# A two-layer image mixer with experts: inverse roots of the first group on ScalarE, the last expert pair summed by TensorE, all orders re-set

## The chip, the cores and the metric

The kernel runs on one core of a Trainium2 chip. The core has five engines, each with its own in-order stream of instructions: TensorE (PE in the profile, with its weight loads shown apart as PEld), VectorE (DVE), ScalarE (ACT), GpSimd (POOL) and SyncE (SP), which here only starts transfers. They wait for one another by semaphores. Time is microseconds of device time for one execution. The kernel before took 530.72 us (median of 3 runs, 529.05 to 530.82).

## The reference

The input is 32 images of 16x16 positions with 64 channels. Two layers follow one another, each with a mixer and a mixture of experts, both with a residual:

```python
x = x + L0_conv(ln(x, 1e-6))      # state-space mixer
t = x + L0_ffn(ln(x, 1e-5))       # 8 experts, top 2 of a softmax
x = t + L1_conv(ln(t, 1e-6))      # divisive normalisation
t = x + L1_ffn(ln(x, 1e-5))       # 8 experts, softmax of the top 2

# L0_conv: u @ W_in -> V, B, C, dt;  dt = softplus(dt + bias)
KV = einsum('bls,blhp->bhsp', B, V * (dt * -exp(A_log)))
y = einsum('bls,bhsp->blhp', C, KV) + V * D
y = ((y - mean) / sqrt(var + 1e-5) * gamma + beta) @ W_out
# L1_conv: per position, Pk = grouped sum of x*x, Ps = 3x3 sum of x*x
x * (1 / sqrt(Pk + Ps + beta + 1e-6)) * gamma_outside + beta_outside
# both ffn: sum over experts of w_e * (gelu(x @ W1 + b1) @ W2 + b2)
```

Layer 0's experts have 128 hidden units, layer 1's 256. ln is the usual normalisation over the 64 channels.

## The kernel before

The 32 images are cut into 8 groups of 4 images, 1024 tokens each, kept as 8 tiles of 128 tokens. Each group goes through four stages: "ab" (LN a, the layer 0 mixer, its own normalisation y-LN, the residual, LN b, the gate), the experts of layer 0, "cd" (LN c, the divisive normalisation with 3x3 taps, LN d, the gate), and the experts of layer 1. The stages of different groups overlap: while TensorE runs the experts of one group, the other engines prepare the stages ab and cd of later ones.

An expert is worked in slots of two products each. TensorE makes hP (line 847, 8 products), ScalarE applies Gelu into H (line 684), and four slots later TensorE makes yP (line 866). VectorE scales yP by the gate weight of each token (line 1199): the first pair of experts straight into an accumulator ACC, the later pairs into YW, which GpSimd adds to ACC (line 550). Layer 0 has 8 slots, layer 1 has 16. At the end of the experts TensorE folds the two halves of ACC into a token-major tile sC (`final`, lines 872 to 880), once for each half of the tokens, VectorE adds the residual (line 1213), and after layer 1 GpSimd issues one transfer of 256 KB to the output (line 557). Gate weights go from VectorE (wgt) through a transposition on TensorE (line 727) and an evacuation on ScalarE (line 594) to a scratch in DRAM and from there, spread over partitions, to WB (lines 430 and 440, on SP).

Inverse roots of the normalisations are made by GpSimd: `variance` scales the sums (line 489) and raises to the power −0.5 (line 492); y-LN has its scaling on VectorE (line 1103) and its power on GpSimd (line 515). ScalarE makes the squares (line 579), evacuates transposes (line 583) and projections (line 606), the softplus for decay (lines 612, 614) and the gate's exp (line 588). Gelu is in one function table of ScalarE, exp and ln in another, and changing between them is an instruction of its own (ACT_TABLE_LOAD at lines 573 and 684). turn_a and turn_b are the transposes of LN a's and LN b's results (line 705), turn_c those of LN c's (line 805). LN results are split in two 16-bit parts, xsplit.

The order on every engine is set by hand. Each stage is a set of named steps, and each engine has a table that gives the slot of every step, counted from the stage's start (`PE_AT`, `ACT_AT`, `DVE_AT`, `POOL_AT`, `SP_AT`; the start itself from AB_SHIFT and CD_SHIFT, lines 91 to 105). `walk` (line 113) goes through all half slots in order and lays down, for an engine, its expert slot and then the steps that fall on it. An engine thus meets the work of several groups interleaved. Groups 0 and 1 have no experts of an earlier group beside their first steps; groups 6 and 7 no ab stage of a later one.

## Time and profile before

| | |
|---|---|
| runs | 530.72, 529.05, 530.82 us |
| profiled execution | 529.8 us, of which the span of instructions is 528.0 us |
| granted TensorE clock, mean | 0.963 of full speed |
| TensorE busy | 459.3 us, 87% of the span |
| VectorE busy | 397.6 us, 75% |
| ScalarE busy | 364.4 us, 69% |
| GpSimd busy | 254.4 us, 48% |
| chain that ended last | TensorE 57%, VectorE 15%, ScalarE 11%, issue 8%, GpSimd 6% |

Busy is time in which the engine executed an instruction. The chain that ended last is followed back from the last instruction to whatever released each step. In a timeline row the first number is the start, the second the duration, then the engine, the source line, the operation, the tile written and the tiles read with their shapes, how many instructions are taken together, and in brackets how long the engine had been idle and which instruction ended that. A duration of several matmuls taken together is from the first one's start to the last one's end.

### The profile page before, as it was taken

To read this page: it belongs to the slowest core of one execution; us is meant where nothing else is said; L and a number is where in the kernel's file an instruction comes from. 1 tells how busy PE (TensorE), PEld (TensorE's weight loads), DVE (VectorE), ACT (ScalarE), POOL (GpSimd) and SP (SyncE) were. 2 spreads that over 40 slices of the span, in tenths; PEclk is the share of its full clock that TensorE was granted. 3 is DMA by queue.
4 is the path that set the end of the run, shared out by engine and by line. 5 is a ranking of instruction groups with operands and counts; after the bars stand their busy time and mean duration, and the time that the engine had idled before them with its cause. 6 is when DMAs were issued, how large, how long until landed. Compare 5 with 4: busy or idle time off the path is not lost.

```text
span 528.0 us, 12523 instructions
## 1 busy us (share of the span) xinstructions
PE 459.3 (87%) x4978; PEld 242.0 (46%) x4978; DVE 397.6 (75%) x832; ACT 364.4 (69%) x445; POOL 254.4 (48%) x217
## 2 busy tenths in 40 slices
PE   0557948954999999999999999999999999899995
PEld 0443534433465445544654455545544444345342
DVE  6766586897889888988898888887968576666332
ACT  2235538444788987998689959896879687786751
POOL 3320463382447373936392648444754453435224
PEclk9999977965999999999999999999999999999999
DMA  7000702500581047302840085006600760240150
GB/s 261 21 2 4 180 1 71 113 2 1 121 185 40 2 98 181 89 1 65 187 117 1 24 190 121 15 4 163 160 23 0 165 160 21 65 100 21 51 128 24
DMA packets 17305, 42.03 MB, mean 80 GB/s; under 512 B 2656, under 2 KB 7904, under 8 KB 17120
## 3 DMA queue, kind: packets, MB, share of 16 engines
q1 hardware_dynamic: 16608, 39.13, 30.5%
q0 software_dynamic: 640, 2.10, 1.3%
...
## 4 chain that ended last, share of the span: by engine, by line
PE 57%; DVE 15%; ACT 11%; issue 8%; POOL 6%; DMA 1%; POOLq 0%; SPq 0%; DVEq 0%; ACTq 0%
PE hP L847 22%; PE yP L866 21%; PE sA L698 7%; PE sC L698 4%; ACT H L684 3%; ACT L684 3%; ACT L573 2%; POOL ACC L550 2%; PE sA L705 1%; POOL stat_n L515 1%; DVE nacc L1155 1%; POOL stat_b L492 1%; DVE YW L1199 1%; DMA WB<-w_scratch 1%; PE sA L756 1%
## 5 line engine op out<-in xcount | busy, mean ns | idle before, releaser
L684 ACT ACTIVATE H<-hP,K 128x1024 f32<-128x1024 f32 x192 | 210.8, 1114 | 58.5 <-PE hP L847 56.3
L847 PE MATMUL hP<-xT,w 128*64 128x512 f16 x1536 | 204.4, 389 | 8.1 <-ACT H L684 8.1
L866 PE MATMUL yP<-H,w 128*64 128x512 f32 x768 | 197.5, 594 | 1.5 <-DVE YW L1199 0.8
L550 POOL TENSOR_TENSOR ACC<-ACC,YW 128x512 f32<-128x512 f32 x96 | 131.9, 1385 | 137.9 <-DVE YW L1199 137.4
L847 PEld LDWEIGHTS hP<-xT,w 128*64 128x64 f16 x1536 | 85.8, 112 | 119.4 <-issue 60.1
L1199 DVE SCALAR_TENSOR_TENSOR YW<-yP,K,WB 128x512 f32<-128x512 f32 x96 | 71.3, 746 | 35.7 <-PE yP L866 28.4
L866 PEld LDWEIGHTS yP<-H,w 128*64 128x64 f32 x768 | 51.8, 137 | 30.1 <-issue 7.0
L1155 DVE SCALAR_TENSOR_TENSOR nacc<-PAD,K,nacc 128x528 f32<-128x528 f32 x56 | 45.5, 812 | 1.4
L515 POOL TENSOR_TENSOR stat_n<-stat_n,neg_half 128x8 f32<-128x8 f32 x8 | 13.7, 1710 | 38.4 <-DVE stat_n L1103 38.4
L1199 DVE SCALAR_TENSOR_TENSOR ACC<-yP,K,WB 128x512 f32<-128x512 f32 x32 | 23.2, 744 | 11.5 <-DMA WB<-w_scratch 7.3
L573 ACT ACT_TABLE_LOAD x21 | 26.9, 1283 | 3.4 <-DVE nacc L1155 3.0
L698 PEld LDWEIGHTS sC<-fold,ACC 128*64 128x64 f32 x512 | 21.2, 145 | 17.7 <-issue 13.2
L684 ACT ACT_TABLE_LOAD x22 | 28.2, 1283 | 0.4
L619 ACT ACTIVATE ysq<-sA 128x512 f32<-128x512 f32 x15 | 9.0, 597 | 23.9 <-PE sA L698 23.6
L698 PE MATMUL sC<-fold,ACC 128*64 128x64 f32 x512 | 21.9, 231 | 3.9 <-POOL ACC L550 2.8
L698 PE MATMUL sA<-win,xTa 128*64 128x152 f16 x236 | 14.6, 268 | 11.3 <-ACT xTa L583 8.1
L579 ACT ACTIVATE xsq<-xcen 128x512 f32<-128x512 f32 x24 | 15.1, 628 | 11.7 <-DVE xcen L958 11.7
L489 POOL TENSOR_SCALAR stat_a<-stat_a 128x8 f32<-128x8 f32 x8 | 1.6, 201 | 38.4 <-DVE stat_a L963 38.4
L606 ACT ACTIVATE proj<-sA 128x456 f32<-128x456 f32 (+1 forms) x22 | 11.1, 505 | 12.5 <-PE sA L698 12.5
L698 PEld LDWEIGHTS sA<-win,xTa 128*64 128x64 f16 x236 | 11.0, 131 | 15.4 <-ACT xTa L583 11.0
L533 POOL TENSOR_TENSOR zT<-nacc,xg 128x512 f32<-128x512 f32 x8 | 10.2, 1271 | 15.3 <-ACT nacc L655 15.3
L1213 DVE TENSOR_TENSOR X<-sC,X 128x256 f32<-128x256 f32 x32 | 13.4, 418 | 3.5 <-PE sC L698 3.3
...
## 6 DMA issues: line engine op xcount, KB each, us to landing
WB<-w_scratch SPq DMA_DIRECT2D x128, 256.0 KB, 5.4
X<-in_x SPq DMA_DIRECT2D x8, 256.0 KB, 5.9
out<-X POOLq DMA_DIRECT2D x8, 256.0 KB, 3.0
...
w_scratch<-wTs SPq DMA_DIRECT2D x16, 32.0 KB, 2.1
...
```

The source lines that it names most:

```text
L515: pool.tensor_tensor(stat["n"][:, 3, :], stat["n"][:, 2, :], neg_half[:, :], ALU.pow)\
L550: pool.tensor_tensor(ACC[ACC_OF[m]][:, cols], ACC[ACC_OF[m]][:, cols], YW[:, u % 4, :], ALU.add).then_inc(summed, 1)
L573: act.preload_act_table_set(EXP_LN)
L579: nc.scalar.activation(d["q"][:, :, :], d["c"][:, :, :], ACT.Square).then_inc(ln_s[L].sem, 1)
L606: nc.scalar.activation(proj[:, tiles, 0:PROJ], a_bank(k, g)[:, 0:cols].rearrange("p (t n) -> p t n", n=PROJ), ACT.Copy, scale=1.0 / WS).th ...
L684: nc.scalar.activation(H[:, s % RING, :], hP[s % 2][:, :], ACT.Gelu, bias=b1[l][:, e * ch + c:e * ch + c + 1], scale=1.0 / WS)\
L698: mm = nc.tensor.matmul(ps[b * C:(b + 1) * C], weights[:, b * C:(b + 1) * C], rhs, start=start, stop=stop)
L847: mm = nc.tensor.matmul(hP[s % 2][b * C:(b + 1) * C, hf * HALF:(hf + 1) * HALF], w1[l][:, sp, w, b * C:(b + 1) * C], xT[l][g % 2][:, hf * ...
L866: mm = nc.tensor.matmul(yP[hf][a * C:(a + 1) * C, :], w2[l][:, (2 * j + a) * ch + c, :], H[:, (2 * ch * j + 2 * c + a) % RING, hf * HALF:( ...
L1155: v.scalar_tensor_tensor(out=nacc[:, 0:rows, :], in0=PAD[:, i:i + rows, j:j + SIDE], scalar=taps[:, 3 * i + j:3 * i + j + 1], in1=nacc[:, ...
L1199: v.scalar_tensor_tensor(out=dst, in0=yP[hf][:, :], scalar=b2[l][:, j:j + 1], in1=WB[l][:, j, cols], op0=ALU.add, op1=ALU.mult).then_inc(s ...
L1213: v.tensor_tensor(dst[g % 2][:, t4, :], ps, res[g % len(res)][:, t4, :], ALU.add).then_inc(fin, 1)
```

## The change

Four things change:

- For group 0 alone, the inverse roots of LN a, of y-LN and of LN b are made by ScalarE as exp(−0.5 ln(scale · sum + eps)), two instructions of 128x8 each (`first_rstd` and the new step `y_sums`). GpSimd's scalings and powers for them, and VectorE's scaling for y-LN, are left out. Two columns of constants hold the eps.
- In the last experts (layer 1, group 7) GpSimd no longer adds the last pair. TensorE folds ACC and that pair's YW into the same sC, one after the other, accumulating: 16 products for each half instead of 8.
- The last group's output leaves in two halves of 128 KB, issued by SP after each half's residual, instead of one transfer of 256 KB issued by GpSimd.
- All five tables, the store's slot and the shifts of the stages have other numbers, so the order changes in every group. Table loads on ScalarE go from 44 to 34: decay and the exp of both gates now stand together.

```diff
-    ab=dict(turn_a=4, proj0=6.5, proj1=8, proj2=8.5, state=20.5, mixer=22.5, y0=23.5, y1=24.5, y_sums=25.5,
-           mix_out=27, turn_b=34.5, gate=38, send=43),
-    cd=dict(turn_c=13, pool0=15, turn_u=23, turn_d=28, gate=29, send=34),
+    ab=dict(turn_a=4, proj0=7, proj1=7.5, proj2=9.5, state=20, mixer=21, y0=22, y1=23, y_sums=24, mix_out=26.5,
+           turn_b=35, gate=38.5, send=42),
+    cd=dict(turn_c=15, pool0=16, turn_u=23, turn_d=28, gate=29.5, send=35.5),
...
-CD_SHIFT = (0, 0, 0, 0, 0, 0, 0, -4)
+CD_SHIFT = (0, 0, 0, 0, 0, 0, 0, -6)
...
+            g = GROUPS - 1
+            for half in range(2):
+                m2 = slice(2 * half, 2 * half + 2)
+                sp.wait_ge(fin, 2 * POS[(1, g)] + half + 1)
+                sp.dma_start(grouped(od, g)[:, m2], tiled(X4[g % 2])[:, m2]).then_inc(last_stored, 16)
...
                 if k == "sums_a":
-                    variance("a", g)
+                    if g >= 1:
+                        variance("a", g)
...
-                elif k == "sums_b":
+                elif k == "sums_b" and g >= 1:
                     variance("b", g)
...
-                if unit and unit[0] >= 1 and unit[2] == CHUNKS[l] - 1:
+                if unit and 1 <= unit[0] < PAIRS - (m == ORDER[-1]) and unit[2] == CHUNKS[l] - 1:
...
+            def first_rstd(L):
+
+                d, st = LN[L], stat[L]
+                act.wait_ge(ln_v[L].sem, ln_v[L].at(0, 3))
+                act.wait_ge(zeroed, 7)
+                exp_ln_tables()
+                nc.scalar.activation(st[:, 2, :], st[:, 1, :], ACT.Ln, bias=eps_ab[:, "ab".index(L):"ab".index(L) + 1],
+                                     scale=1.0 / d["w"]).then_inc(ln_p[L].sem, 1)
+                act.wait_ge(ln_p[L].sem, ln_p[L].at(0, 1))
+                nc.scalar.activation(st[:, 3, :], st[:, 2, :], ACT.Exp, scale=-0.5).then_inc(ln_p[L].sem, 1)
...
+                elif k == "y_sums" and g == 0:
+                    act.wait_ge(ysm.sem, ysm.at(g))
+                    exp_ln_tables()
+                    nc.scalar.activation(stat["n"][:, 2, :], sA[:, 0:T], ACT.Ln, bias=eps_ab[:, 1:2],
+                                         scale=1.0 / INNER).then_inc(yvar.sem, 1)
...
-                pe.wait_ge(summed, sums_until(8 * POS[m] + 6 + half))
+                last = m == ORDER[-1]
+                if last:
+                    u = 8 * POS[m] + 2 * (PAIRS - 1) + half
+                    pe.wait_ge(summed, sums_until(u - 2))
+                    pe.wait_ge(scaled, u + 1)
...
-                    mm = product(sC[:, t * C:(t + 1) * C], ACC[ACC_OF[m]][:, col:col + P], fold[:, :])
+                    mm = product(sC[:, t * C:(t + 1) * C], ACC[ACC_OF[m]][:, col:col + P], fold[:, :], stop=not last)
+                    if last:
+                        mm = product(sC[:, t * C:(t + 1) * C], YW[:, u % 4, t * P:(t + 1) * P], fold[:, :], start=False)
```

ScalarE in the first two groups, from the y-LN of group 0 on; before (yT and ysq belong to y-LN, the suffix _b to LN b, xTa is turn_a's result for group 1, proj its projections):

```order
L620 ACTIVATE yT<-yP 128x512
L579 ACTIVATE xsq_b<-xcen_b 128x512
L583 ACTIVATE xTa<-sA 128x1024
L606 ACTIVATE proj<-sA 128x3x152 x2
L606 ACTIVATE proj<-sA 128x2x152
L579 ACTIVATE xsq<-xcen 128x512
L583 ACTIVATE xT_0<-sA 128x1024
```

The same place now:

```order
L653 ACTIVATE yT<-yP 128x512
L627 ACTIVATE stat_n<-sA,eps_ab 128x8
L630 ACTIVATE stat_n<-stat_n 128x8
L605 ACTIVATE xTa<-sA 128x1024
L590 ACTIVATE xsq_b<-xcen_b 128x512
L639 ACTIVATE proj<-sA 128x3x152
L598 ACTIVATE stat_b<-stat_b,eps_ab 128x8
L601 ACTIVATE stat_b<-stat_b 128x8
L639 ACTIVATE proj<-sA 128x3x152
L639 ACTIVATE proj<-sA 128x2x152
L605 ACTIVATE xT_0<-sA 128x1024
```

The roots have come in; xTa has moved ahead of the squares of LN b, and the squares of the next LN a (xsq) are gone from here to a later place.

TensorE at the start of group 1's layer 0 experts, before (wgt is the transposition of the gate weights, xnrm turn_c, Vs the mixer state of the next group):

```order
L698 MATMUL sA<-gw0,xT0_1 64x8 x32
L847 MATMUL hP0<-xT0_1,w1_0 64x512 x8
L847 MATMUL hP1<-xT0_1,w1_0 64x512 x8
L727 MATMUL sA<-ident32,wgt0 64x128
L847 MATMUL hP0<-xT0_1,w1_0 64x512 x8
L805 MATMUL sC<-ident32,xnrm2 128x128 x4
L847 MATMUL hP1<-xT0_1,w1_0 64x512 x8
L756 MATMUL sA<-Vs,proj 32x128 x8
```

The same place now:

```order
L731 MATMUL sA<-gw0,xT0_1 64x8 x32
L880 MATMUL hP0<-xT0_1,w1_0 64x512 x8
L880 MATMUL hP1<-xT0_1,w1_0 64x512 x8
L880 MATMUL hP0<-xT0_1,w1_0 64x512 x8
L760 MATMUL sA<-ident32,wgt0 64x128
L880 MATMUL hP1<-xT0_1,w1_0 64x512 x8
L789 MATMUL sA<-Vs,proj 32x128 x8
L880 MATMUL hP0<-xT0_1,w1_0 64x512 x8
L899 MATMUL yP0<-H,w2_0 64x512 x2
L838 MATMUL sC<-ident32,xnrm2 128x128 x4
```

One more hP stands ahead of the gate weights, and turn_c has moved behind the first yP.

GpSimd in a steady group, before (ACC1 belongs to layer 1; X2b is the residual plus a bias for cd):

```order
L492 TENSOR_TENSOR stat_b<-stat_b,neg_half 128x8
L550 TENSOR_TENSOR ACC1<-ACC1,YW 128x512 x3
L489 TENSOR_SCALAR stat_c<-stat_c 128x8
L492 TENSOR_TENSOR stat_c<-stat_c,neg_half 128x8
L489 TENSOR_SCALAR stat_a<-stat_a 128x8
L492 TENSOR_TENSOR stat_a<-stat_a,neg_half 128x8
L550 TENSOR_TENSOR ACC1<-ACC1,YW 128x512
L497 TENSOR_TENSOR xsplit<-xcen,xsplit 128x8x64
L550 TENSOR_TENSOR ACC1<-ACC1,YW 128x512 x2
```

The same place now:

```order
L500 TENSOR_TENSOR stat_b<-stat_b,neg_half 128x8
L559 TENSOR_TENSOR ACC1<-ACC1,YW 128x512 x2
L497 TENSOR_SCALAR stat_c<-stat_c 128x8
L500 TENSOR_TENSOR stat_c<-stat_c,neg_half 128x8
L538 TENSOR_TENSOR X2b<-X2_1,K 128x512
L497 TENSOR_SCALAR stat_a<-stat_a 128x8
L500 TENSOR_TENSOR stat_a<-stat_a,neg_half 128x8
L559 TENSOR_TENSOR ACC1<-ACC1,YW 128x512 x2
L505 TENSOR_TENSOR xsplit<-xcen,xsplit 128x8x64
```

The roots of LN c and LN a and the X2b addition now stand ahead of both adds of the third pair; before, one of these was done first, and X2b stood behind the adds of the fourth pair, which follow xsplit in both.

## Rows read from the trace of the kernel before

**Rows 1.** Busy time by stretch: PE, PEld, DVE, ACT, POOL; PEclk; DMA share; GB/s.

```profile
78.00:129.50 51.50, 34.58 (x430) 20.62 (x429) 40.55 (x92) 27.88 (x41) 23.21 (x19) 0.73 0.21 48
175.00:390.00 215.00, 210.54 (x2374) 108.63 (x2368) 183.39 (x381) 176.36 (x215) 124.46 (x100) 1.00 0.37 88
390.00:516.00 126.00, 119.10 (x1060) 56.04 (x1062) 76.70 (x157) 94.29 (x101) 50.50 (x42) 1.00 0.31 75
```

**Rows 2.** LN a of group 0: VectorE's timeline; ScalarE's row by shape.

```profile
8.70 0.69 DVE L979 TENSOR_TENSOR xcen<-xcen,stat_a 128x512 f32<-128x512 f32 x1 [2.08 <-POOL stat_a L492]
...
L566 ACT ACTIVATE expa<-K 128x8 f32<-128x8 f32 x1 | 0.2, 209 | 2.0 <-DMA K<-in_consts 2.0
```

**Rows 3.** y-LN of group 0: timelines of TensorE and GpSimd.

```profile
30.73 1.98 PE L698 MATMUL yP<-wout_g,yT 128*64 128x64 f32 x32
...
31.18 1.65 POOL L515 TENSOR_TENSOR stat_n<-stat_n,neg_half 128x8 f32<-128x8 f32 x1 [7.51 <-DVE stat_n L1103]
```

**Rows 4.** TensorE's timeline, 37 to 50 us.

```profile
37.54 0.97 PE L698 MATMUL sA<-win,xTa 128*64 128x152 f16 x12 [3.98 <-ACT xTa L583]
...
42.01 1.06 PE L705 MATMUL sA<-ident,xsplit_b 128*64 128x128 f16 x16 [0.52 <-ACT proj L606]
...
49.86 0.27 PE L727 MATMUL sA<-ident,wgt 128*64 128x128 f32 x1 [1.10 <-DVE wgt L1043]
```

**Rows 5.** Group 1 before its gate: timelines of GpSimd and TensorE.

```profile
64.58 8.31 POOL L550 TENSOR_TENSOR ACC<-ACC,YW 128x512 f32<-128x512 f32 x6
...
71.03 0.58 PE L698 MATMUL sA<-win,xTa 128*64 128x152 f16 x12 [2.73 <-ACT xTa L583]
...
76.96 1.07 PE L705 MATMUL sA<-ident,xsplit_b 128*64 128x128 f16 x16 [2.30 <-DVE xsplit_b L986]
```

**Rows 6.** Gates of groups 1 and 2: TensorE's timeline.

```profile
85.28 0.27 PE L727 MATMUL sA<-ident,wgt 128*64 128x128 f32 x1 [1.97 <-DVE wgt L1043]
85.48 1.26 PE L847 MATMUL hP<-xT,w 128*64 128x512 f16 x8
87.15 1.09 PE L805 MATMUL sC<-ident,xnrm 128*128 128x128 f32 x4 [0.41 <-DVE xnrm L974]
...
129.64 0.39 PE L727 MATMUL sC<-ident,wgt 128*64 128x128 f32 x1 [4.28 <-DVE wgt L1043]
```

**Rows 7.** Steady part: TensorE's waits in 175 to 390 (total, times, longest); timelines.

```profile
PE hP L847 <- ACT H L684: 4.3, 8, 0.9
...
229.97 1.28 ACT L573 ACT_TABLE_LOAD   x1
...
248.09 2.71 POOL L550 TENSOR_TENSOR ACC<-ACC,YW 128x512 f32<-128x512 f32 x2
...
253.86 0.64 PE L698 MATMUL sC<-fold,ACC 128*64 128x64 f32 x16
```

**Rows 8.** Tail: TensorE's waits in 390 to 516 (total, times, longest).

```profile
PE hP L847 <- ACT H L684: 3.9, 7, 1.4
PE sA L705 <- DVE xsplit_b L986: 1.2, 1, 1.2
```

**Rows 9.** The end: timelines of VectorE, TensorE and GpSimd.

```profile
521.00 0.75 DVE L1199 SCALAR_TENSOR_TENSOR YW<-yP,K,WB 128x512 f32<-128x512 f32 x1 [0.96 <-PE yP L866]
523.97 0.42 DVE L1213 TENSOR_TENSOR X<-sC,X 128x256 f32<-128x256 f32 x1 [1.23 <-PE sC L698]
...
521.52 0.69 PE L698 MATMUL sC<-fold,ACC 128*64 128x64 f32 x16 [0.57 <-POOL ACC L550]
523.24 0.69 PE L698 MATMUL sC<-fold,ACC 128*64 128x64 f32 x16 [1.03 <-POOL ACC L550]
...
524.69 0.77 POOL L557 DMA_DIRECT2D out<-X  x1 [1.59 <-DVE X L1213]
```

**Rows 10.** DMA issues: last store (of 515 to 528); scratch writes of the page. KB, us to landing.

```profile
out<-X POOLq DMA_DIRECT2D x1, 256.0 KB, 2.7
...
w_scratch<-wTs SPq DMA_DIRECT2D x16, 32.0 KB, 2.1
```

55 lines of the change are left out of this document (35 added, 20 removed).

## The prediction

> **What bounds the kernel now.** I read the busy time by stretch first, because the mean shares hide that the limit changes along the run. Each row there is one stretch; its length less TensorE's busy time is TensorE's idle time. In 175 to 390 us TensorE is idle 215.00 − 210.54 = 4.46 us, or 2%: it is the bound, and nothing that another engine saves there counts unless a wait of TensorE ends earlier [rows 1]. Before that it is different: 16.92 us of the 51.50 in 78 to 129.5 are idle, and the timeline shows waits of 2 to 4 us earlier too [rows 4, 5]. After it, 390 to 516 has 6.90. So the first 129.5 us (the first groups, with few experts of an earlier group to hide behind) and the last 140 us are where time can be saved.
>
> Then I read the timeline in those stretches and looked, for every idle row of TensorE, at the releaser in brackets. The second number is the duration, the bracket the idle time just before.
>
> **The start: inverse roots on ScalarE, and the new order.** Group 0 has three inverse roots in a row, and nothing runs beside them that the next step doesn't need.
>
> LN a: VectorE waits 2.08 us for GpSimd, from its sums to the normalisation [rows 2]. The same tile shape, 128x8, took ScalarE 0.21 us; two of them and three hand-overs of 0.04 us, as between TensorE's last fold (523.24 + 0.69) and VectorE's 523.97 [rows 9], give 0.55. Gain 2.08 − 0.55 = 1.5 us.
>
> y-LN: the power takes 1.65 us, to 32.83, but TensorE's output product, which VectorE needs as well, runs beside it until 30.73 + 1.98 = 32.71 [rows 3]. So the root hides behind that product and is worth 32.83 − 32.71 = 0.1: the place where an edit of 1.65 us buys nearly nothing.
>
> LN b: the same two GpSimd instructions on the same shape become the same two on ScalarE, 1.5 again. In the order, ScalarE now evacuates xTa of group 1 ahead of the squares of LN b, where TensorE waited 3.98 us for it at 37.54. The projections of group 1 therefore leave the way of the transposes of LN b, which stood 0.52 us behind them at 42.01: 0.5 more. Sum to the first gate: 1.5 + 0.1 + 1.5 + 0.5 = **3.6 us**; the transposition of its weights comes at 49.86 − 3.6 = 46.2 [rows 4].
>
> Group 1's LN b stands on GpSimd behind six expert adds, 8.31 us from 64.58, and TensorE waits 2.73 and 2.30 us for what follows from it [rows 5]. Those adds follow the first experts, so they move by the 3.6 with them, and these waits stay as long as they are. More comes in the second gate: TensorE waits 1.97 us at 85.28 for the gate weights and then 0.41 us for LN c's result at 87.15, and the 1.09 us of turn_c run before the fourth hP may start [rows 6]. The new order lets three hP go ahead of the weights' transposition and puts turn_c behind the first yP; VectorE gets to the weights before the sums of LN c. turn_c costs its 0.5 of half-speed work later instead of 1.09 + 0.41 = 1.5 here (gain 1.0), VectorE's reduction of LN c no longer stands in the middle of the softmax (0.7, as its 128x512 row in [rows 2]), and the third hP, 1.26 us at 85.48, is done before the weights come (0.9 of it, since ScalarE must first empty its buffer): **2.6 us**. The third gate's wait of 4.28 us at 129.64 is then spent on two hP instead of idling; as ScalarE and VectorE can't do the next step sooner, I count nothing more for it. Sum of the start: 3.6 + 2.6 = **−6.2 us**. Bounds: −3.1 (the three roots alone, 1.5 + 0.1 + 1.5 = 3.1, if the new order gives nothing) and −10.5 (the 4.28 fully filled on top).
>
> **The steady part.** ScalarE now changes to the exp table and back once for decay and both gates, where before it did so twice. One load takes 1.28 us, and TensorE waited for Gelu 8 times in 215 us, 4.3 us together and 0.9 at the longest: in each of the four periods once for the one switch, up to 0.9, and once for the other, some 0.2 [rows 7]. The merged switch has one small instruction more, about 0.2 as the 128x8 row: TensorE waits some 1.1 to 1.2 at one place where it waited 4.3 / 4 = 1.1 at two. ScalarE gains two loads, 2.6 us, a period and isn't the bound, so the five periods give **+0.5** at the most likely. Bounds: −4.5 (all idle time of 175 to 390 goes) and +1.5.
>
> **The tail.** 390 to 516 has 6.90 us of idle time; at the steady rate (4.46 in 215) it would have 2.6, so 4.3 is excess. The waits are short: seven for Gelu make 3.9, the longest 1.4, and one for the split of LN b makes 1.2 [rows 8]. The y-LN's root stands 1.5 slots earlier in the new tables and the transposes of LN b half a slot later, which should take the 1.2 away; the Gelu waits come after table switches, of which there are fewer. But the last group's convolution is put 2 slots earlier and competes with experts. I take about half of the excess, **−2.0**; bounds −4.3 and +2.
>
> **The end.** VectorE's last scaling ends at 521.75, then came the add, fold, residual and the store's issue on GpSimd [rows 9]. Now TensorE adds the last pair itself: the first half's fold may start when yP is done, at 521.0, instead of 521.52, with twice the products (2 × 0.69 less the pipelining, some 1.15 us). The second half writes the same sC tile and waits until VectorE has read the first: 521.0 + 1.15 + 0.1 + 0.43 = 522.7, then 1.15 + 0.1 + 0.42 brings 524.4. The row of before ends at 523.97 + 0.42 = 524.4 as well: **the adds taken off GpSimd buy nothing**. The store: GpSimd took 524.69 − 524.39 = 0.30 us to react, 0.77 to issue, and 2.7 until 256 KB had landed; 32 KB from SP's queue land in 2.1 [rows 10]. Half a store lies between the two, and nearer to the large one in bytes; the reaction and part of the issue go too. I take −0.6; bounds −1.3 (2.1 and no reaction) and +0.3 (SP slower to issue two).
>
> The Trainium skill, page "DMA: Bandwidth & Descriptors", section "Anatomy of one DMA — SWDGE (gpsimd) path", gives a DMA a fixed 2.0 us and only bytes / 436e3 on top, which speaks against the halving: as an estimate 2.6 us for 256 KB and 2.3 for 128 KB, so −0.3 for the term instead of −0.6. The rows agree that size counts for little (2.7 against 2.1 for an eighth of it).
>
> **Sum.** −3.6 − 2.6 + 0.5 − 2.0 − 0.6 = −8.3 on the profiled execution's 529.8 us (span 528.0 and 1.8 around it): 521.5. The median of the runs, 530.72, lies 0.9 above the profiled execution, so **522.4** is what I forecast.
>
> **Rivals.**
> *The lead is eaten after the first gate.* All groups share the queues behind it, and the first group's experts need their second weights and GpSimd's adds at their own time. For it: group 1's waits at 71.03 and 76.96 are for ScalarE and VectorE, not for the first gate itself [rows 5]. Against it: those follow GpSimd's adds, which follow the experts. Then only −3.6 + 0.5 − 0.6 = −3.7 stays, the tail's excess included as unchanged: 530.7 − 3.7 = 527.0.
>
> *GpSimd's queue becomes the bound (slower).* stat_c, the X2b addition and stat_a now stand ahead of both adds of layer 1's third pair (before, X2b stood behind the fourth pair's and one of the third's was done first), and GpSimd works in order. Those wait for VectorE's sums, which wait for squares that ScalarE makes only after the merged switch. Before, the last two adds ended at 248.09 + 2.71 = 250.80 and the fold that needs them began at 253.86: 3.1 us of margin [rows 7]. X2b, one GpSimd operation of the adds' shape and so some 2.71 / 2 = 1.4 us, moves ahead: 1.7 left. If the chain to stat_a comes more than 1.7 us later than I think, TensorE waits for the rest in every group. At 3.7 us late it is 2.0 in each of six groups, +12, and −8.3 becomes +3.7: 534 by the same 0.9. The point where it decides is 8.3 / 6 + 1.7 = 3.1 us of delay. Against it: ScalarE is freed of 2.6 us a period.
>
> *The clock comes up as well.* The granted clock was 0.73 in 78 to 129.5 and 1.00 from 175 on [rows 1]: TensorE was idle 17 of those 51.5 us. Some 34.6 us of its work ran there. With 7 us less idle time the clock may be near 0.85: 34.6 × (1 − 0.73 / 0.85) = 4.9 us less work, of which what isn't hidden behind other waits is perhaps 3.5: 522.4 − 3.5 = 519. The Trainium skill, page "TensorE: Matmul & The Clock Gate", section "HAM oscillation — how this bites in real kernels", says that idle gaps of TensorE bring its clock down to 1.2 GHz; the rows agree, 0.73 there against 1.00 in 175 to 390.
>
> *It doesn't do what it says.* The last pair's part is already counted at nothing. If the new order moves waits without removing any (the tables trade one wait for another), only the roots of LN a and the store stay, with the steady part's +0.5 against them: −1.5 − 0.6 + 0.5 is about 529.1, no change.
>
> **How the numbers follow.** Forecast 0.57, with its own range 520 to 525; lead eaten 0.16 (525 to 528.5); clock 0.12 (517 to 520); no change 0.07; GpSimd's queue 0.08 (531 to 536). A measurement of this kernel can tell 0.5%, 2.65 us, from no change, so faster means under 528.1: 0.57 + 0.12 + most of 0.16 = 0.83; same 0.09 (the 0.07 and the slowest of the lead eaten); slower 0.08. The range that leaves out the queue, the no-change case and the tip of the clock's is 517.5 to 528.0.
>
> **What would show it.** LN a of group 0 ending 1.5 us earlier and the first gate's transposition of weights at about 46.2 confirm the first term. TensorE's idle time between the second gate and the third group's experts, 16.9 us in 78 to 129.5 before, should fall by some 3 to 6 us. A steady stretch of 215 us must keep its idle time under some 6 us: above that the GpSimd rival has it, and a fold that waits for ACC on GpSimd would show it by name. The last fold should begin near the scaling's start and the residual of the last half end no earlier than before, counted from the last yP. I am wrong if the period grows, or if the first gate's lead is not there any more when the third group's experts begin.

## The result and the profile after

The changed kernel takes 529.01 us (median of 22 runs, 527.54 to 530.59), the kernel before 531.23 in its 22 runs: a ratio of 0.9959 [0.9944, 0.9974], or −2.2 us. It is a little faster, by 0.4%, which is inside the 0.5% that I had called no change; the forecast was 522.4 with a range of 517.5 to 528.0, so it missed.

The two profiled executions don't show the 2.2: they took 529.8 before and 530.0 after. One execution stands off its median by about that much (before's lies 1.4 under its median, after's 1.0 over), and the runs below show one reason: the same instructions run at another granted clock in another execution. I therefore compare the traces point by point.

By stretch (length, busy time of PE, PEld, DVE, ACT and POOL, granted clock, DMA share, GB/s) the trace of after reads, to be set against [rows 1]:

```profile
78.00:129.50 51.50, 36.27 (x409) 20.86 (x406) 42.77 (x101) 26.89 (x40) 23.03 (x19) 0.73 0.22 48
...
175.00:390.00 215.00, 211.10 (x2368) 111.58 (x2366) 186.44 (x381) 166.42 (x209) 122.94 (x100) 1.00 0.38 88
390.00:516.00 126.00, 118.72 (x1048) 54.70 (x1046) 76.15 (x156) 90.76 (x98) 48.34 (x40) 0.99 0.31 73
```

TensorE's idle time in 78 to 129.5 is 15.23 us, where it was 16.92: 1.7 less, not 3 to 6. In the steady stretch it is 3.90 instead of 4.46, and yet the period, from one switch of ScalarE's table to the same one a group later, is 55.37 us (178.83 to 234.20 to 289.57) where it was 55.05: fewer waits and a longer period. In 390 to 516 it is 7.28 instead of 6.90.

TensorE's timeline at the places of [rows 4 to 6]:

```profile
46.04 0.27 PE L760 MATMUL sA<-ident,wgt 128*64 128x128 f32 x1 [1.48 <-DVE wgt L1086]
...
83.06 0.42 PE L760 MATMUL sA<-ident,wgt 128*64 128x128 f32 x1
83.41 1.82 PE L880 MATMUL hP<-xT,w 128*64 128x512 f16 x8
...
107.19 1.10 PE L851 MATMUL sC<-ident,zT 128*128 128x128 f32 x4 [3.89 <-POOL zT L542]
...
120.99 1.02 PE L731 MATMUL sA<-gw,xT 128*64 128x8 f16 x32 [0.46 <-ACT xT L605]
121.84 3.63 PE L880 MATMUL hP<-xT,w 128*64 128x512 f16 x16
129.51 0.39 PE L760 MATMUL sC<-ident,wgt 128*64 128x128 f32 x1 [4.04 <-DVE wgt L1086]
```

How far after is ahead of before at the same instruction (minus is earlier):

| point of TensorE's stream | before | after | lead |
|---|---|---|---|
| first gate, weights turned | 49.86 | 46.04 | −3.8 |
| second gate, fourth hP (in after turn_c still to come) | 88.17 | 83.41 | −4.8 |
| the same products behind it done, turn_c among them | 92.16 | 88.17 | −4.0 |
| turn_a of group 2 | 106.84 | 102.65 | −4.2 |
| zT of group 0 turned | 109.34 | 107.19 | −2.2 |
| third gate, product | 124.34 | 120.99 | −3.3 |
| third gate, weights turned | 129.64 | 129.51 | −0.1 |
| first yP of the third group (in after turn_c still to come) | 138.21 | 136.62 | −1.6 |
| the 28th Gelu | 157.82 | 156.53 | −1.3 |
| the 124th Gelu, four periods later | 377.59 | 377.42 | −0.2 |
| the 148th Gelu | 429.72 | 429.35 | −0.4 |
| the 181st Gelu | 496.83 | 498.61 | +1.8 |
| the last yP | 516.49 | 518.27 | +1.8 |
| end of the last residual | 524.39 | 525.88 | +1.5 |
| end of the span | 528.0 | 528.2 | +0.2 |

The two orders differ, so a lead is only as good as its point: at the fourth hP of the second gate it looks like 4.8, and once both have done the same products it is 4.0. It is made at the first gate, lost between 103 and 130 us (2.0 at zT, where after waits 3.89 us and before 1.85; 3.2 at the third gate, of which running two hP ahead gives 1.5 back), melts by 0.32 a period, turns into a lag behind 430 us, and the end gets 1.6 back. The experiments go through these stations.

### The profile page after: what moved, and what is told of

Same layout as the page of the kernel before. It is cut to its first block, busy times and chain, and to the rows that moved or that the text cites. A ratio compares the mean times of both kernels' runs of the same rounds, so it can differ in the third digit from the quotient of the medians.

```text
span 528.2 us, 12578 instructions
## 1 busy us (share of the span) xinstructions
PE 465.2 (88%) x5010; PEld 245.1 (46%) x5010; DVE 402.8 (76%) x833; ACT 353.8 (67%) x441; POOL 244.4 (46%) x209
## 4 chain that ended last, share of the span: by engine, by line
PE 72%; DVE 11%; ACT 9%; issue 5%; POOL 3%; DVEq 0%; ACTq 0%; POOLq 0%
PE hP L880 28%; PE yP L899 26%; PE sA L731 7%; PE sC L731 5%; ACT H L717 3%; ACT L584 2%; ACT L717 2%; PE sA L738 1%; DVE nacc L1198 1%; PE sA L789 1%; PE sC L851 1%; PE sC L838 1%; DVE YW L1242 1%; POOL stat_b L500 1%; PE sC L738 1%
## 5 line engine op out<-in xcount | busy, mean ns | idle before, releaser
L880 PE MATMUL hP<-xT,w 128*64 128x512 f16 x1536 | 208.0, 394 | 7.1 <-ACT H L717 7.1
L559 POOL TENSOR_TENSOR ACC<-ACC,YW 128x512 f32<-128x512 f32 x94 | 128.9, 1389 | 93.6 <-DVE YW L1242 93.6
L880 PEld LDWEIGHTS hP<-xT,w 128*64 128x64 f16 x1536 | 88.8, 113 | 125.0 <-issue 69.4
L1198 DVE SCALAR_TENSOR_TENSOR nacc<-PAD,K,nacc 128x528 f32<-128x528 f32 x56 | 47.4, 847 | 1.5
L497 POOL TENSOR_SCALAR stat_c<-stat_c 128x8 f32<-128x8 f32 x8 | 1.6, 196 | 72.5 <-DVE stat_c L1006 72.5
L524 POOL TENSOR_TENSOR stat_n<-stat_n,neg_half 128x8 f32<-128x8 f32 x7 | 11.5, 1647 | 40.4 <-DVE stat_n L1146 40.4
```

The lines of the kernel that those rows point to most:

```text
L524: pool.tensor_tensor(stat["n"][:, 3, :], stat["n"][:, 2, :], neg_half[:, :], ALU.pow)\
L559: pool.tensor_tensor(ACC[ACC_OF[m]][:, cols], ACC[ACC_OF[m]][:, cols], YW[:, u % 4, :], ALU.add).then_inc(summed, 1)
L880: mm = nc.tensor.matmul(hP[s % 2][b * C:(b + 1) * C, hf * HALF:(hf + 1) * HALF], w1[l][:, sp, w, b * C:(b + 1) * C], xT[l][g % 2][:, hf * ...
L1198: v.scalar_tensor_tensor(out=nacc[:, 0:rows, :], in0=PAD[:, i:i + rows, j:j + SIDE], scalar=taps[:, 3 * i + j:3 * i + j + 1], in1=nacc[:, ...
```

## Experiments

Each kernel is the one before or the changed one with the edit shown. Some steps had to move for one group only; for that `walk` reads the slot of a step through a table `only`:

```diff
-                    if slot == start + s:
+                    if slot == start + at.get("only", {}).get((name, g, step), s):
```

All runs, against runs of the kernel before on the same chip (its medians were 530.9 to 531.6):

| run | what it is | median (runs) | ratio [95%] |
|---|---|---|---|
| e1_roots_only | before + roots on ScalarE | 530.85 (12) | 1.0005 [0.9985, 1.0025] |
| e12_order_only | before + the first gate's order | 531.1 (12) | 0.9989 [0.9966, 1.0012] |
| e8_roots_early | both, LN b's root ahead of the projections | 526.37 (7) | 0.9917 [0.9888, 0.9945] |
| e3_old_orders | after with before's tables | 529.07 (12) | 0.9963 [0.9945, 0.9981] |
| e2_end_only | before + the new end | 529.82 (12) | 0.9991 [0.9968, 1.0015] |
| e5_zt_first | after + zT of group 0 first | 527.02 (7) | 0.9919 [0.9889, 0.9948] |
| e6_third_gate | after + third gate's weights first | 530.45 (12) | 0.9978 [0.9959, 0.9997] |
| e4_adjacent | after + weights turned together | 529.38 (12) | 0.9959 [0.9936, 0.9983] |
| e7_late_turn_c | after + turn_c of group 7 later on TensorE | 535.68 (6) | 1.0094 [1.0057, 1.0131] |
| e9_turn_c_both | the same on ScalarE too | 528.61 (9) | 0.9953 [0.9934, 0.9972] |
| f1_taps_split | after + group 6's taps in pairs | 529.66 (10) | 0.9974 [0.9949, 1.0000] |
| f3_taps_as_before | after + taps where before has them | 530.43 (10) | 0.9988 [0.9966, 1.0010] |
| f5_zt_shield | f3 + zT of group 6 earlier | 528.55 (10) | 0.9947 [0.9926, 0.9967] |
| e10_mended | e5 + e9 | 526.21 (6) | 0.9907 [0.9881, 0.9933] |
| f2_taps_and_mended | e10 + f1 | 527.03 (8) | 0.9926 [0.9904, 0.9948] |
| f4_all_mended | e10 + f3 | 526.35 (4) | 0.9916 [0.9884, 0.9949] |
| f6_all_three | e10 + f5 | 525.44 (5) | 0.9909 [0.9875, 0.9942] |
| e11_best | before's tables + early order + roots + end | 526.03 (6) | 0.9896 [0.9869, 0.9923] |

### The first gate: what makes the 3.8 us

e1_roots_only moves the three roots to ScalarE in the old order.

```diff
-    ab=dict(sums_a=-15.5, turn_a=5, proj0=6, ...
+    ab=dict(sums_a=-15.5, rstd_a=-6.5, turn_a=5, proj0=6, ..., y_sums=25.5, sums_b=27.5, rstd_b=32.5, ...
...
+            def first_rstd(L):
```

> The kernel before with the first group's three inverse roots on ScalarE and nothing else: its old orders, with the new steps put where GpSimd had them. Theory A (the new orders lost what the roots won): the transposition of the first gate's weights comes 3.1 us earlier (46.7 instead of 49.86), the lead is carried into the steady part, and the time falls by 2.5 to 3 us, ratio 0.995. Rival B (the third gate takes any lead): TensorE still gets the third group's gate weights at 129.6 and the time stays within 0.7 us, ratio 0.999 to 1.001.

Measured: no change in the time, and 0.4 us at the first gate (49.45 for 49.86). ScalarE's, VectorE's and TensorE's timelines of e1 tell why:

```profile
38.57 0.55 ACT L631 ACTIVATE proj<-sA 128x456 f32<-128x456 f32 x1 [1.06 <-PE sA L723]
39.02 0.29 ACT L590 ACTIVATE stat_b<-stat_b,eps_ab 128x8 f32<-128x8 f32 x1
...
39.59 0.69 DVE L1006 TENSOR_TENSOR xcen_b<-xcen_b,stat_b 128x512 f32<-128x512 f32 x1 [2.27 <-ACT stat_b L593]
...
49.45 0.27 PE L752 MATMUL sA<-ident,wgt 128*64 128x128 f32 x1 [1.09 <-DVE wgt L1070]
```

The root of LN b stands on ScalarE behind two projections of the next group; VectorE waits 2.27 us for it. It had centred LN b 1.6 us earlier than before (33.54 for 35.13), and loses most of that here. The new order of this stretch alone, e12_order_only:

```diff
+    only={("ab", 1, "turn_a"): 3, ("ab", 2, "sums_a"): -10}      # ScalarE
+    only={("ab", 2, "centre_a"): -13}                            # VectorE
```

> The kernel before with nothing but the order in the first gate's stretch: xTa of group 1 ahead of LN b's squares on ScalarE, and the centring and squares of group 2 behind the first gate's work. The roots stay on GpSimd. By the prediction's sum the roots carry 3.1 of the 3.6 us and the order 0.5: ratio 0.999, first gate's weights transposed at 49.4. By the rival (LN b's root was behind the centring of group 2 anyway, so that the order frees what the roots alone could not) the order alone gives 1.0 to 1.5 us: first gate at 48.4 to 48.9.

TensorE's timeline of e12, where the roots are still GpSimd's:

```profile
41.27 1.07 PE L707 MATMUL sA<-ident,xsplit_b 128*64 128x128 f16 x16 [1.96 <-DVE xsplit_b L988]
...
49.12 0.39 PE L729 MATMUL sA<-ident,wgt 128*64 128x128 f32 x1 [1.10 <-DVE wgt L1045]
```

That is 0.7 at the gate, and nothing that the time shows. Both together, e8_roots_early, with the root of LN b moved ahead of the first projection:

```diff
+    only={("ab", 0, "rstd_b"): 30.5, ("ab", 1, "turn_a"): 3, ("ab", 2, "sums_a"): -10}      # ScalarE
+    only={("ab", 2, "centre_a"): -13}                                                       # VectorE
```

> The kernel before with the three roots on ScalarE, its old orders and its old end, and in the first gate's stretch alone the order that the changed kernel has there: xTa of group 1 ahead of LN b's squares, LN b's root ahead of the projections, the centring of group 2 later. The run with the roots alone had put LN b's root behind projections, so that it won 0.4 us at the first gate instead of 3.1. Theory A: now the first gate's weights are transposed at 46.2 and the 3.6 us are carried into the steady part: 2.5 to 3.5 us under before, ratio 0.994. Rival B: the lead is there at the first gate and gone at the third, ratio 0.998 to 1.001.

TensorE's timeline of e8:

```profile
46.10 0.39 PE L754 MATMUL sA<-ident,wgt 128*64 128x128 f32 x1 [1.10 <-DVE wgt L1072]
...
128.59 0.39 PE L754 MATMUL sC<-ident,wgt 128*64 128x128 f32 x1 [4.28 <-DVE wgt L1072]
```

3.8 us at the gate, as in after: 0.4 by the roots at e1's slots, 0.7 by the order, and the other 2.7 with both and with LN b's root ahead of the projections. As long as it stands behind them it gives back what the first roots win, and as long as GpSimd makes it the transposes wait for its power. What the roots bring in the old order with this one step moved was not run, so how the 2.7 splits stays open.

### The new tables

e3_old_orders is the changed kernel with before's tables and shifts (and slots for the three new steps as in e1).

> The changed kernel with the five tables and shifts of before (roots and end together, no new orders). Theory A: the sum of both, 4 to 4.6 us under before, near 527, and so 2 us under the changed kernel: the new orders cost time. Rival B: the end's 1.6 us alone, 529.6, and the new orders are worth 0.6 us.

Measured: 529.07, the same as after. All the new slots together are worth nothing that can be measured: what they win at the gates they give back. e3 also shows whether a lead lasts. It ran at the same low clock at the start as e8 (0.90 and 0.81 in 0 to 45 and 45 to 78 us), so the two can be compared. TensorE's timeline of e3:

```profile
49.45 0.39 PE L761 MATMUL sA<-ident,wgt 128*64 128x128 f32 x1 [1.10 <-DVE wgt L1087]
...
131.97 0.39 PE L761 MATMUL sC<-ident,wgt 128*64 128x128 f32 x1 [4.27 <-DVE wgt L1087]
```

The lead of e8 is 3.35 at the first gate, 3.38 at the third, and 3.38 at the table switch near 175 us (173.88 and 177.26). In the old order the first gate's lead is carried whole; the rival that all groups share queues which eat it is refuted there. In the new order something else eats it.

### Where the lead goes: zT behind four adds

GpSimd's timeline of after ahead of the 3.89 us wait at 107.19:

```profile
99.66 5.71 POOL L559 TENSOR_TENSOR ACC<-ACC,YW 128x512 f32<-128x512 f32 x4
105.33 1.71 POOL L542 TENSOR_TENSOR zT<-nacc,xg 128x512 f32<-128x512 f32 x1
```

ScalarE had nacc ready at 102.81. zT stands two slots later in the new table (21.5 for 19.5), behind two more adds. e5_zt_first:

```diff
+    only={("cd", 0, "scale"): 19.5})      # GpSimd
```

> The changed kernel with one step moved on GpSimd, in the first cd stage alone: the product zT ahead of the third and fourth expert adds of that place instead of behind them. In the changed kernel ScalarE had nacc ready at 102.8 us, GpSimd made zT from 105.33, and TensorE waited 3.89 us for it at 107.19. Theory E (the start's lead was lost first in this queue): zT starts at 102.9, TensorE's turn_u at 104.8, the third group's gate products come some 2.4 us earlier, and the time falls by 1.5 to 2.4 us, to 527. Rival F (the third gate is bound by VectorE's gate chain and eats what comes earlier): the gate products come earlier, but the time stays within 0.7 us of 529.0.

GpSimd's and TensorE's timelines of e5:

```profile
102.97 1.28 POOL L543 TENSOR_TENSOR zT<-nacc,xg 128x512 f32<-128x512 f32 x1 [0.42 <-ACT nacc L689]
...
104.39 0.72 PE L852 MATMUL sC<-ident,zT 128*128 128x128 f32 x4 [1.01 <-POOL zT L543]
...
108.51 1.12 PE L732 MATMUL sC<-fold,ACC 128*64 128x64 f32 x16 [2.89 <-POOL ACC L560]
```

zT is turned 2.8 us earlier; the fold that needs the adds now waits 2.89, and 1.6 is left at the third gate (weights at 127.90 for 129.51). The ratio goes from 0.9959 to 0.9919, 2 us by intervals that just touch. The pair e9 and e10 further below differs by the same edit: its ratios are 0.9953 and 0.9907, with intervals apart, and its third gate goes from 131.43 to 129.70. So two slots of one step in one group took back about as much as the whole change brings. How much of the 1.6 lasts hangs on the clock: in 130 to 135 us it was 0.50 in after and 0.80 in e5, and the Gelu at 167.98 comes 2.8 earlier; in e9 and e10 it was 0.50 in both, and 1.0 is left.

### The third gate: the next wait stands right behind

In after VectorE works without a gap from 120.57 to 130.25 on the softmaxes of two gates, one inside the other, with LN c's centring between. The first weights are ready at 129.37, 8.8 us behind the first of these instructions; in before, where the second softmax follows the first, it took 5.6 us (123.92 to 129.50). That is the 3.2 us of lead that go here. e6_third_gate sets one gate behind the other:

```diff
+    only={("ab", 2, "send"): 43}                                       # TensorE
+    only={("cd", 1, "sums_c"): 12}                                     # ScalarE
+    only={("cd", 0, "weights"): 33, ("cd", 1, "centre_c"): 10.5}       # VectorE
```

> The changed kernel with the order at the third group's gate alone changed: VectorE finishes layer 1's gate weights ahead of layer 0's top 2 and makes the centring of LN c behind both, ScalarE's squares for it follow the first Gelus, and TensorE transposes layer 0's weights after the third hP. In the changed kernel both transpositions waited until 129.51 and 130.40, with hP standing behind them. Theory E: the third hP no longer waits for VectorE and starts at some 128 instead of 130.72; the time falls by 2 to 2.5 us, to 526.7. Rival F (what follows is held by another wait of the same length, or by the half clock): within 0.7 us of 529.0.

TensorE's and ScalarE's timelines of e6:

```profile
127.28 0.42 PE L763 MATMUL sC<-ident,wgt 128*64 128x128 f32 x1
130.71 1.05 PE L883 MATMUL hP<-xT,w 128*64 128x512 f16 x8 [3.01 <-ACT H L720]
...
127.46 0.26 ACT L613 ACTIVATE gt<-gt 128x64 f32<-128x64 f32 x1 [3.98 <-DVE gt L1049]
...
128.25 1.28 ACT L720 ACT_TABLE_LOAD   x1
129.54 1.11 ACT L720 ACTIVATE H<-hP,K 128x1024 f32<-128x1024 f32 x1
```

TensorE turns the weights without a wait and then stands 3.01 us for Gelu: the exp of both gates shares one stay in the exp table now, so the first Gelu waits for the second gate's sums whatever the first does. The merged table switch is the next wait here. The time is 530.45, if anything slower.

### The steady period

In after the two transpositions of gate weights stand apart, each between products of the experts; e4_adjacent puts them side by side.

```diff
+    only={("ab", g, "send"): 41.5 for g in range(2, 8)})      # TensorE
```

> The changed kernel with one step moved on TensorE: from group 2 on, the transposition of the layer 0 gate weights directly behind that of layer 1's instead of one yP later. A period of 24 slots took 55.38 us after and 55.05 before although TensorE waited less. Theory C (a product of another height between 64-row products costs time at both of its edges): the period falls by 0.2 to 0.3 us to 55.1, and the time by some 1.3 us. Rival D (the longer period is of another origin, as more traffic in memory or longer single products): the period stays at 55.4 and the time as it is.

TensorE's timeline of e4:

```profile
240.33 0.30 PE L761 MATMUL sC<-ident,wgt 128*64 128x128 f32 x1
240.47 0.27 PE L761 MATMUL sA<-ident,wgt 128*64 128x128 f32 x1
...
250.29 1.08 PE L900 MATMUL yP<-H,w 128*64 128x512 f32 x4 [0.21 <-DVE YW L1243]
```

From the hP ahead of them to the second hP behind them it takes 3.95 us (239.35 to 243.30), in after 4.20 (238.81 to 243.01): 0.25 less. But 7 us later TensorE waits 0.21 for VectorE, and the period is 55.37 as without the edit (234.74 to 290.11). In after the same yP already starts 1.00 behind its hP (249.75 for 248.75), its neighbours 0.86: a wait too short for its row to show. So the cost of setting the transpositions apart is real, but VectorE's scaling holds TensorE right behind it. Why it costs 0.25 is not shown, since the rows give both kinds of product the same form, 128*64. Nor was it settled what else makes up the 0.32; by the starts of its products, waits left out, TensorE works 54.43 us a period in after and 53.98 in before, and 0.35 of that lies in yP.

### The end

e2_end_only is before with the last pair added by TensorE and the store in two halves.

```diff
-                pe.wait_ge(summed, sums_until(8 * POS[m] + 6 + half))
+                    pe.wait_ge(summed, sums_until(u - 2))
+                    pe.wait_ge(scaled, u + 1)
...
+                sp.dma_start(grouped(od, g)[:, m2], tiled(X4[g % 2])[:, m2]).then_inc(last_stored, 16)
```

> The kernel before with only the end changed: the last pair added by TensorE and the last output in two halves from SP. By the two traces it took 11.5 us from the start of the last group of yP to the end of the span before, and 9.9 after: both theories expect 1.6 us less, ratio 0.997; the prediction on record had 0.6, ratio 0.9989. VectorE's last residual should end 7.6 us after that start (7.9 before) and the span 2.3 us behind it (3.6 before).

Measured: from the start of the last yP to the end of the residual 7.61 us, to the end of the span 9.9; before 7.90 and 11.5; after 7.61 and 9.9. So −0.3 by the folds and −1.3 by the store in both traces. The median says −1.5 with an interval that holds zero. TensorE's, VectorE's and SP's timelines of after and its DMA row:

```profile
518.27 4.46 PE L899 MATMUL yP<-H,w 128*64 128x512 f32 x20
...
525.46 0.42 DVE L1256 TENSOR_TENSOR X<-sC,X 128x256 f32<-128x256 f32 x1 [1.25 <-PE sC L731]
525.91 0.38 SPq L474 DMA_DIRECT2D out<-X  x1
...
out<-X SPq DMA_DIRECT2D x2, 128.0 KB, 1.8
```

SP issues 0.03 us after the residual and 128 KB land in 1.8 us, less than either of the two between which I had set them (2.7 and 2.1) [rows 10].

### The tail

TensorE's waits in 390 to 516 of after (total, times, longest), against [rows 8]:

```profile
PE sC L838 <- DVE xnrm L1017: 2.3, 1, 2.3
PE yP L899 <- DVE YW L1242: 2.3, 2, 1.7
PE hP L880 <- ACT H L717: 2.0, 4, 0.9
```

The Gelu waits fell from 3.9 to 2.0 as forecast and the one for the split is gone, but two new ones came: turn_c of group 7 waits for LN c, and yP for VectorE's scaling beside the taps of group 6. VectorE's timelines of before and then after show where LN c was lost, in its sums of squares:

```profile
444.40 0.69 DVE L963 TENSOR_REDUCE stat_c<-xsq 128x8 f32<-128x512 f32 x1
```

```profile
447.13 0.68 DVE L1006 TENSOR_REDUCE stat_c<-xsq 128x8 f32<-128x512 f32 x1
449.88 2.71 DVE L1017 TENSOR_TENSOR xnrm<-xcen,stat_c 128x256 f32<-128x256 f32 x2 [1.41 <-POOL stat_c L500]
```

In before they stand ahead of the gate's softmax, in after behind it. On TensorE turn_c keeps its slot: two later in the table, two earlier by the shift. e7_late_turn_c puts it two slots later on TensorE alone.

```diff
+    only={("cd", 7, "turn_c"): 17, ("cd", 7, "pool0"): 18})      # TensorE
```

> The changed kernel with one step moved on TensorE: turn_c of the last group two slots later, and the first pool step behind it as well. In the changed kernel TensorE waited 2.33 us for it at 452.74, and then ran at a granted clock of 0.79 to 0.87 until 460 where before it had 1.00; by the Gelus on both sides of the place it lost 4.4 us there. Theory G (the tail lost the time at this one step, by the wait and the clock after it): wait and low clock go, and the time falls by 3.5 to 4.4 us, to 525. Rival H (the wait only moves to the next step that needs VectorE): 0 to 1 us.

ScalarE's and TensorE's timelines of e7:

```profile
454.95 0.71 ACT L675 ACTIVATE PAD<-sC 128x256 f32<-128x256 f32 x2 [2.84 <-PE sC L839]
...
458.86 1.92 PE L881 MATMUL hP<-xT,w 128*64 128x512 f16 x8 [3.94 <-ACT H L718]
```

Slower by 1.3% than after: ScalarE's evacuation of turn_c kept its place, waited 2.84 us for it in order, and Gelu behind it made TensorE wait 3.94; the clock fell too, to 0.69 in 455 to 460. A step has to be moved on every engine that it touches. e9_turn_c_both does so by one slot:

```diff
+    only={("cd", 7, "turn_c"): 16, ("cd", 7, "pool0"): 17})      # TensorE
+    only={("cd", 7, "turn_c"): 16})                              # ScalarE
```

> The changed kernel with turn_c of the last group one slot later on TensorE and on ScalarE, and the first pool step on TensorE behind it. The run that moved it on TensorE alone had ScalarE wait at its own old place, with Gelu behind it: a new wait of 3.94 us. Theory G: TensorE's wait of 2.33 us at this place falls to some 0.6 and its clock stays at 1.00 from 450 to 460; the time falls by 2.5 to 4 us from 529.0, to 526. Rival H: VectorE delivers one slot later as well, the wait stays near 2 us, and the time within 0.7 us.

The wait fell from 2.33 to 0.62, and from the table switch near 179 to the end of the span it took 347.6 us instead of 349.4. The medians don't tell e9 from after. e5 settles why: from that switch on it has after's very instructions and the same 2.33 us wait, and yet takes 347.7. By stretch, after and then e5:

```profile
450.00:455.00 5.00, 2.67 (x16) 1.33 (x16) 4.90 (x7) 3.83 (x8) 4.96 (x4) 0.87 0.00 2
455.00:460.00 5.00, 5.00 (x28) 1.66 (x24) 2.96 (x6) 3.38 (x3) 1.27 (x1) 0.79 0.01 3
```

```profile
445.00:450.00 5.00, 2.67 (x19) 0.85 (x14) 3.59 (x4) 3.77 (x4) 4.83 (x5) 1.00 0.01 2
450.00:455.00 5.00, 5.00 (x34) 2.20 (x36) 4.58 (x9) 4.40 (x7) 3.40 (x3) 1.00 0.02 5
```

The same 2.67 us of work beside the same wait; behind it the granted clock fell to 0.79 in after and stayed at 1.00 in e5. It fell behind this wait in after, e4, f1 and f3, and didn't in e5, e6 and f5. Those where it fell take 349.0 to 349.9 from the switch to the end, e5, e6 and f5 347.7, 347.7 and 347.3. So 1.7 us of after's lag here is a clock that fell in this execution, and removing the wait (e9) buys 0.1 where it doesn't fall, and a guard against the 1.7 where it would. From the 148th to the 181st Gelu it takes 67.1 us in before, 69.3 in after and 67.6 in e5: 1.7 by the clock and 0.5 by the order.

The second wait. Timelines of VectorE and GpSimd in after:

```profile
417.38 4.06 DVE L1198 SCALAR_TENSOR_TENSOR nacc<-PAD,K,nacc 128x528 f32<-128x528 f32 x4
421.36 0.74 DVE L1242 SCALAR_TENSOR_TENSOR YW<-yP,K,WB 128x512 f32<-128x512 f32 x1
...
417.54 1.73 POOL L559 TENSOR_TENSOR ACC<-ACC,YW 128x512 f32<-128x512 f32 x1 [4.04 <-DVE YW L1242]
```

Four taps keep the scaling waiting, and took 4.06 us where the four of before took 3.17:

```profile
422.54 3.17 DVE L1155 SCALAR_TENSOR_TENSOR nacc<-PAD,K,nacc 128x528 f32<-128x528 f32 x4
```

The stretch in which this wait lies is no loss against before, all the same: from the 124th Gelu to the 148th the lead grows by 0.2. f1_taps_split sets a scaling behind each pair:

```diff
+    only={("cd", 6, "pool2"): 19, ("cd", 6, "pool3"): 20})      # VectorE
```

> The changed kernel with one thing moved: the taps of the divisive normalisation of group 6 on VectorE go in three pairs with one scaling of an expert's output after each, instead of four taps, one scaling, two taps. Theory A: in the changed kernel TensorE's waits of 1.67 us at 422.25 and 0.63 us at 425.28 are scalings that stand behind four taps (4.06 us) and two (2.45 us); apart they fall below 0.5 us together, the stretch from the hP at 416.09 to the yP at 427.02 (10.93 us) shrinks by 1.5 to 2.3, and from the table load near 178.8 to the end of the span it takes 347.1 to 347.9 instead of 349.4. Theory B: VectorE's sum of work is the limit there (taps stretched beside GpSimd), so the wait only moves: the last pair of taps ends later, the transposition of zT behind it waits 1 us or more longer, and 349.4 stays within 0.5.

Timelines of VectorE and GpSimd in f1:

```profile
417.93 2.45 DVE L1199 SCALAR_TENSOR_TENSOR nacc<-PAD,K,nacc 128x528 f32<-128x528 f32 x2
...
420.96 2.46 DVE L1199 SCALAR_TENSOR_TENSOR nacc<-PAD,K,nacc 128x528 f32<-128x528 f32 x2
...
418.09 1.72 POOL L560 TENSOR_TENSOR ACC<-ACC,YW 128x512 f32<-128x512 f32 x1 [4.03 <-DVE YW L1243]
...
421.12 1.73 POOL L560 TENSOR_TENSOR ACC<-ACC,YW 128x512 f32<-128x512 f32 x1 [1.30 <-DVE YW L1243]
```

The theory fell: the wait went from 2.3 to 1.7, 0.6 more stood before zT, and 349.4 became 349.9. Each scaling now releases one GpSimd add beside the next pair of taps, and that costs the pair 0.9 us (2.45 for 1.56 alone). f3_taps_as_before puts the taps at before's slots:

```diff
+    only={("cd", 6, "pool1"): 17, ("cd", 6, "pool2"): 19.5, ("cd", 6, "pool3"): 20})      # VectorE
```

> The changed kernel with the six last taps of group 6 put on VectorE as the kernel before has them: a pair ahead of three scalings, then four in a row, where GpSimd's adds are done or not yet due. Splitting the taps in three pairs had cost, not gained: each pair then ran beside one GpSimd add and took 2.45 us where a pair alone takes 1.56. Theory C (what makes the wait is the overlap with GpSimd's adds): the pair takes 1.56 again, the four at most 3.6, TensorE's waits for scaling at 420 to 427 (2.3 us) fall below 1.0, and from the table load near 178.8 to the end of the span it takes 347.8 to 348.5 instead of 349.4. Theory D (the experts' rate there is set by VectorE's whole work, overlap or not): the waits stay at 1.7 to 2.3 and 349.4 within 0.4.

That missed too, at 349.4: the pair took 1.56, but three adds (4.19 us from 419.57) reached 2.3 us into the four taps, which took 4.52. In before, zT stands on GpSimd behind two of these adds and waits there for the taps, and so holds the third add back. f5_zt_shield restores that as well:

```diff
+    only={("cd", 6, "scale"): 19.5})      # GpSimd, on top of f3
```

> The changed kernel with group 6's taps placed as before and, on GpSimd, zT of group 6 two slots earlier, as the kernel before has it: GpSimd then stands waiting for the taps' result behind two adds, and the third add follows after. With the taps alone moved, three adds ran beside the four taps (4.19 us beside 4.52) and 349.4 stayed. Theory C, mended (the overlap costs): the four taps take 3.2 to 3.6, TensorE's waits for scaling at 419 to 427 fall from 1.5 to below 0.7, and from the table load near 179 to the end of the span it takes 348.2 to 348.9. Theory D (VectorE's whole work): waits stay near 1.5, 349.4 within 0.3.

VectorE's timeline of f5:

```profile
417.33 1.56 DVE L1200 SCALAR_TENSOR_TENSOR nacc<-PAD,K,nacc 128x528 f32<-128x528 f32 x2
...
421.48 3.64 DVE L1200 SCALAR_TENSOR_TENSOR nacc<-PAD,K,nacc 128x528 f32<-128x528 f32 x4
```

The wait for scaling fell to 0.6, and from the switch to the end it took 347.3. Against e5, where the clock held as well, that is 0.4 less. So the overlap makes this wait, but most of what goes comes back: all listed waits of TensorE add up to 7.2 us in after and 6.6 in f5, since one for zT (0.6) came in and Gelu's grew from 2.0 to 2.3. The worth of the taps' overlap, some 0.4, rests on single executions and stays open.

### Together

e10_mended joins e5 and e9; f2, f4 and f6 add the edits of f1, f3 and f5 to it.

> The changed kernel with both single moves, zT of the first cd stage ahead and turn_c of the last group one slot later on both engines. If the two places add, zT's 2.0 us (measured) and what the run with turn_c alone shows: 523.5 to 525. If the tail eats it, 527.

> The same split of group 6's taps on top of the version with zT first and group 7's turn_c later on both engines (526.21 us, from the table load to the end of the span 347.6). Theory A: 345.3 to 346.1 and a median near 524.5. Theory B: 347.6 within 0.5 and the median unchanged near 526.2.

> The same taps on top of the version with zT first and group 7's turn_c later on both engines (347.6 us from the table load to the end of the span, 526.21 us). Theory C: 346.0 to 346.7 and a median near 525.2. Theory D: 347.6 within 0.4, median unchanged.

> The same on top of the version with zT of group 0 first and group 7's turn_c later on both engines (347.6 us from the table load to the end of the span). Theory C: 346.4 to 347.1, median near 525.5. Theory D: 347.6 within 0.3, median near 526.3.

From the switch to the end they take 347.6, 348.1, 347.6 and 347.3, and their ratios lie within one another's intervals: e10's gain over after is e5's, and the taps add nothing that can be told. e11_best is before's tables with e8's early order, the roots and the new end:

> The old orders with the three roots on ScalarE, the changed kernel's order in the first gate's stretch alone, and the changed end. The run without the end was 5.2 us under before by the medians, and the end alone 1.5: if they add, 524.5 to 525.5 and under both kernels. If not (the end's gain was noise: its interval reached 1.0015), 526.4.

526.03 us, 0.9896 of before and so about 0.6% under after. It beats both kernels without any of the new tables; e10 and f6 are not told apart from it.

## Why the prediction was wrong

**First gate, −3.6: right along the path, but not as a price list.** It measured −3.8, and the transposition of weights came at 46.04 where I had said 46.2. LN a's root is ready 1.4 us earlier (VectorE normalises at 7.28, in [rows 2] at 8.70), and the y-LN's root adds 0.2, nearly nothing, as forecast. LN b's root adds 1.4 (VectorE normalises LN b at 36.16 for 39.24) and the order 0.7 (its transposes start at 38.19 for 42.01), where I had 1.5 and 0.5. But such terms are not what each edit brings alone: the roots in e1 brought 0.4 and the order in e12 0.7. My lower bound, the three roots alone with 3.1, stood for a kernel in which LN b's root also goes ahead of the projections.

**Second gate, −2.6: nearly all of it missing.** The lead grew from 3.8 to 4.8 at the fourth hP, but to 4.0 once turn_c is done as well: −0.2. The third hP did go ahead of the weights, and their wait of 1.97 us is gone. But the transposes of LN b ahead of this gate waited 2.98 us where they had waited 2.30, the third hP waited 0.90 for Gelu, and in 80 to 85 us the granted clock was 0.50, its lower level of 1.2 GHz, so that the third and the fourth hP took 1.9 and 1.8 us.

**That the start's 6.2 is carried: the step that failed.** Of 6.2 only 4.0 was there behind the second gate, and 1.3 was left at the 28th Gelu. I looked for what the change moves earlier and not for what it moves later. zT of group 0 went two slots back on GpSimd, behind two more adds, and cost 2.0 of the lead. At the third gate I let VectorE come no sooner; it came later, with one softmax inside the other, and the weights followed their product by 8.5 us instead of 5.3. The two hP that I had set into that wait gave 1.5 back. I had written that I am wrong if the lead is not there when the third group's experts begin; 1.6 of it was, and turn_c still to come.

**Steady part, +0.5: the sign right by luck.** It measured 0.32 a period and +1.1 from the 28th to the 124th Gelu. My +0.5 was for longer waits at the one table switch, and these waits fell, from 4.3 us in 175 to 390 to 3.8. The idle time fell with them, so the check that I had set for it (idle time under 6 us) passed while the period grew: the loss is in work that takes longer, not in waits. I had counted only waits. The other sign that I had named, that the period grows, did show it.

**Tail, −2.0: wrong.** It measured +2.0 from the 124th Gelu to the 181st, the upper bound: 0.2 gained up to 430 us, then 1.7 lost by the clock that fell in this execution and 0.5 by the order. The table switches did save Gelu waits (3.9 to 2.0), and the split's wait went. The wait for turn_c was not in the sum. My risk was the last group's convolution, two slots earlier; turn_c kept its slot, and its wait comes from LN c's sums, which VectorE takes behind the softmax. Nor does the y-LN's root stand 1.5 slots earlier, as I had it: these are TensorE's sums for it, and the root on GpSimd moved by one (25 to 24).

**End, −0.6: the mechanism right, the store mis-sized.** The adds taken off GpSimd buy 0.3, nearly nothing, as worked out. The store brought 1.3, the end of the range. The halves are SP's: 1.8 us for 128 KB, as long as 32 KB from the same queue in this trace. The Trainium skill's rule in "DMA: Bandwidth & Descriptors", section "Anatomy of one DMA — SWDGE (gpsimd) path", would have made it −0.3, as an estimate; it is a rule for transfers that GpSimd issues.

**The rivals.** "It doesn't do what it says" came nearest, with 529.1, and by its reason: e3, without any of the new tables, takes 529.07. Its sum was luck in part, since it counted 1.5 for LN a's root and 0.6 for the store, where the roots alone bring nothing that the time shows (e1) and the store 1.3. "The lead is eaten after the first gate" had 527.0 and the right place, but its reason, queues that all groups share, holds in neither order: in the old one the lead is carried whole (e8), in the new one it goes at one step's slot (e5) and one softmax. GpSimd's queue did not become the bound: no fold waits for ACC in 175 to 390. The clock did not come up: 0.73 in 78 to 129.5 before and after. A chance of 0.09 was put on within 0.5%, where the result is. With −3.8 − 0.2 at the gates, 2.7 lost by the 28th Gelu, +1.1, +2.0 and −1.6 the sum is +0.2, which is what the profiled pair shows, and without the fallen clock it is −1.5, not far from the medians' −2.2.
